# Seven loads per expert pair moved from SyncE's DMA queue to ScalarE's

**Profiler page.** The page is one execution under the profiler, slowest core; times in us unless marked ns, Lnnn a source line. Parts: engine busy times, 40 slices in busy tenths (PEclk is TensorE's granted clock), DMA queues, the critical chain, the costliest instruction groups (busy, mean ns, idle before and its releaser), DMA issues.

```text
span 1825.8 us, 29249 instructions
## 1 busy us (share of the span) xinstructions
PE 1677.3 (92%) x10064; PEld 1007.6 (55%) x10064; DVE 1336.0 (73%) x2270; ACT 986.7 (54%) x1548; POOL 637.9 (35%) x596
## 2 busy tenths in 40 slices
PE   7999998887899999999999899999999998999977
PEld 2666665542464656465655555555656464645446
DVE  4899998765768676767777777777686877686724
ACT  3444444344565656556565566665656565656542
POOL 1455544610233333323243333333333233333234
PEclk9999999977999999999999999999999999999887
DMA  2455555755657575656566655657565667573431
GB/s 88 173 191 203 180 188 210 187 136 118 143 134 168 135 184 122 161 140 179 126 164 139 155 133 156 164 127 176 147 167 137 140 155 172 122 169 81 161 103 37
DMA packets 152871, 272.72 MB, mean 149 GB/s; under 512 B 24356, under 2 KB 63908, under 8 KB 150436
## 3 DMA queue, kind: packets, MB, share of 16 engines
q1 hardware_dynamic: 152740, 271.04, 57.1%
HBM read 164.54 MB, written 46.66 MB: 116 GB/s over the span
## 4 chain that ended last, share of the span: by engine, by line
PE 55%; DVE 16%; DMA 13%; issue 6%; ACT 5%; SPq 2%; POOL 2%; ACTq 0%; DVEq 0%; POOLq 0%
PE b_shared L1263 10%; DMA z_turned<-o_raw 8%; PE b_shared L1247 7%; PE b_st L1194 7%; PE b_o L1209 7%; DVE neg_max L1562 6%; PE a_bank L301 5%; PE b_max L1172 5%; PE a_scores L275 4%; DMA stack<-shift 2%; ACT prob_b L1396 2%; PE b_shared L1222 2%; DMA z_scratch<-rz_turned 1%; PE b_shared L1156 1%; PE b_shared L1146 1%
## 5 line engine op out<-in xcount | busy, mean ns | idle before, releaser
L1562 DVE TENSOR_REDUCE neg_max<-b_max 128x2 f32<-128x1024 f32 x507 | 620.3, 1223 | 288.7 <-PE b_max L1172 283.8
L1396 ACT ACTIVATE prob_b<-b_st 128x1024 f32<-128x1024 f32 x512 | 526.2, 1028 | 475.7 <-PE b_st L1194 474.5
L1446 POOL TENSOR_TENSOR rstd_b<-var_eps_b,minus_half 128x1 f32<-128x1 f32 x128 | 91.3, 713 | 564.2 <-DVE var_eps_b L1568 564.2
L1194 PE MATMUL b_st<-stack 49*128 49x512 f32 x1024 | 261.2, 506 | 23.8 <-DMA stack<-shift 13.8
L1209 PE MATMUL b_o<-prob_b,v_aug 128*32 128x512 f32 x2048 | 281.2, 622 | 0.1
L1172 PE MATMUL b_max<-stack 48*128 48x512 f32 x1014 | 232.5, 454 | 39.6 <-DVE neg_max L1562 36.7
L1194 PEld LDWEIGHTS b_st<-stack 49*128 49x128 f32 x1024 | 98.4, 187 | 240.8 <-ACT prob_b L1396 109.1
L1439 POOL TENSOR_TENSOR hid_parts<-hid_full,hid_parts 128x512 fp32r<-128x512 f32 x128 | 169.1, 1322 | 153.0 <-ACT hid_full L1380 153.0
L1263 PE MATMUL b_shared<-w,hid_parts 128*128 128x256 f32 x1536 | 202.3, 286 | 5.7 <-DVE act_parts L1593 4.8
L1263 PEld LDWEIGHTS b_shared<-w,hid_parts 128*128 128x128 f32 x1536 | 188.7, 191 | 23.0 <-issue 21.7
L1172 PEld LDWEIGHTS b_max<-stack 48*128 48x128 f32 x1014 | 99.0, 191 | 99.4 <-DVE neg_max L1562 82.0
(11 more groups left out here) (126 smaller groups left out, 2085.2 us busy)
## 6 DMA issues: line engine op xcount, KB each, us to landing
stack<-qk_parts SPq DMA_DIRECT2D x384, 128.0 KB, 5.7
w_a<-w_scratch SPq DMA_DIRECT2D x32, 1024.0 KB, 5.7
w<-w_scratch SPq DMA_DIRECT2D x64, 512.0 KB, 5.5
w_scratch<-w_parts SPq DMA_DIRECT2D x48, 512.0 KB, 3.7
w_b<-w_scratch SPq DMA_DIRECT2D x16, 1024.0 KB, 6.8
w_full<-in_w_all SPq DMA_DIRECT2D x48, 256.0 KB, 3.9
rows<-in_rows SPq DMA_DIRECT2D x16, 768.0 KB, 5.3
x2T_scratch<-x2T_parts_a SPq DMA_DIRECT2D x8, 1024.0 KB, 4.4
```

Of the source, the lines that this page charges most:

```text
L1194: last = pe.matmul(st_banks[:, k, :], k_stack[stack_rows(h, 1), h // 2, kc * P:(kc + 1) * P], q_stack[stack_rows(h, 1), h // 2, :], start= ...
L1396: act.activation(prob[:, s % RING, :, :].rearrange("p n q -> p (n q)"), st_banks[:].rearrange("p n q -> p (n q)"), ACT.Exp).then_inc(prob_ ...
L1562: dve.tensor_reduce(neg_max[:, g, qc, half:HG:2], max_banks_of(n, m)[:], X, ALU.max, negate=True).then_inc(max_done, 1)
```

**Starting point.**

| what | value |
|---|---|
| median of 3 runs | 1828.26 us (1828.09 to 1831.88) |
| profiled execution: its own time, its span | 1827.56 us, 1825.8 us |
| TensorE busy | 1677.3 us (92%) |
| VectorE busy | 1336.0 us (73%) |
| ScalarE busy | 986.7 us (54%) |
| GpSimd busy | 637.9 us (35%) |
| mean granted TensorE clock | 0.963 |
| DMA, queue q1 (all of SyncE's) | 271.04 MB, 57.1% of 16 engines |

**Task.**

```python
x = x + xattn(layernorm(x), ctx, ctx, W_q, W_k, W_v, W_o)        # 16 heads, 64 keys
h = layernorm(x)
gate = h.mean(1) @ gate_w.T + gate_b                             # top 2 of 4 experts
def encoder_layer(x, e):                                         # 16 heads of 16, 512 keys
    q, k, v = split(x @ in_proj_w[e].T + in_proj_b[e], 3)
    o = softmax(q @ k.T / 4) @ v
    x = layernorm(x + o @ out_proj_w[e].T + out_proj_b[e])       # ln1
    ff = relu(x @ lin1_w[e].T + lin1_b[e]) @ lin2_w[e].T + lin2_b[e]
    return layernorm(x + ff)                                     # ln2
out = x + sum over the 2 chosen experts of gate weight * encoder_layer(h, e)
```

**Modification.** The loads of `rows`, `w_2` (four pieces), `w_out` and `x2` move out of SyncE's program into ScalarE's, at steps 3, 6, 10, 12 and 18 of each pair. ScalarE reads the expert's number from SBUF into a register for them, twice per pair. Their waits move with them. In the last, short pass the same loads are issued behind the last copy of `o_raw`.

```diff
+    keep["index_in"], keep["first_in"] = index_in, first_in
+W_2_LOADED, W_OUT_LOADED = (3, 6, 10, 12), 18
         def sync(sp, gates):
-            def load_w_out(e): ...
-            def load_rows(e): ...
-            def load_w_2(e, k): ...
-            def load_x2(n): ...
             def iteration(i, before, left):
-                e_here = expert_of(i, before == 0)
+                if left == 1:
+                    e_here = expert_of(i)
...
                         store_sums(i - 2)
-                    load_rows(e_last)
-                    load_w_2(e_last, 0)
                     gather_o(i - 1, 3)
-                    load_w_2(e_last, 1)
                     inverses_out(i - 1, 1)
                     inverses_back(i - 1, 1)
                 shift_rows(i, 1)
...
-                if before:
-                    load_w_2(e_last, 2)
...
                 gather_o(i, 0)
-                if before:
-                    load_w_2(e_last, 3)
                 shift_rows(i, 2)
...
-                if before:
-                    taken(i, PROJ + 3)
-                load_w_out(e_here)
-                load_x2(i)
                 gather_o(i, 1)
...
             def main():
                 in_order(iteration)(sp)
-                e_last = expert_of(PAIRS - 1)
                 gather_o(PAIRS - 1, 3)
-                sp.wait_ge(acc_ready, (PAIRS - 1) * T)
-                load_rows(e_last)
                 inverses_out(PAIRS - 1, 1)
                 inverses_back(PAIRS - 1, 1)
-                for k in range(4):
-                    load_w_2(e_last, k)
...
         def scalar(act, gates):
+            def expert_of(i, first=False):
+                return act.value_load((first_index if first else index)[:, bass.ds(i, 1)], min_val=0, max_val=E - 1)
+            # load_w_out, load_rows, load_w_2, load_x2: as they were, with act.dma_start
+            def loads(i, s, before):
+                if before and s in W_2_LOADED:
+                    if s == W_2_LOADED[0]:
+                        if before == 1:
+                            act.wait_ge(keep["index_in"], DMA)
+                        e_last[0] = expert_of(i - 1)
+                        if before >= 2:
+                            act.wait_ge(acc_ready, (i - 1) * T)
+                        load_rows(e_last[0])
+                    load_w_2(e_last[0], W_2_LOADED.index(s))
+                if s == W_OUT_LOADED:
+                    if before:
+                        act.wait_ge(slot_taken[bank_of(PROJ + 3)], slot_count(i, PROJ + 3))
+                    else:
+                        act.wait_ge(keep["first_in"], DMA)
+                        for t in range(T):
+                            act.wait_ge(of_a.tile_stored[t], B * 2 * DMA + DMA)
+                        for k in range(2):
+                            act.wait_ge(of_a.piece_out[k], B * 3 * DMA)
+                    load_w_out(expert_of(i, before == 0))
+                    load_x2(i)
...
                     if before:
                         of_last_pair(i, s)
+                    loads(i, s, before)
                     if left > 1:
                         for u in QK_HIGH.get(s, ()):
                             high_part(i + 1, u)
...
             def main():
                 in_order(iteration)(act)
                 take_o(PAIRS - 1, GROUPS - 1)
+                e = expert_of(PAIRS - 1)
+                act.wait_ge(acc_ready, (PAIRS - 1) * T)
+                load_rows(e)
+                for k in range(4):
+                    load_w_2(e, k)
```

More of the change, by code:

```diff
@@ L929, in load_x2T @@
                     "o p h c n -> p (o h) c n")).then_inc(x2T_in, DMA)
-            def load_w_out(e):
-                sp.dma_start(w_out[:].bitcast(F32), whole(pieces, e)[:, 3].rearrange(
-                    "o p h (c n) -> p (o h) c n", c=C)).then_inc(w_out_in, DMA)
             def load_w_1(e, half):
@@ L938, in load_w_1 @@
                     sp.dma_start(b_hid[:], whole(dram["b_hid"], e).rearrange("o p n -> p (o n)")).then_inc(w_1_in[0], DMA)
[L940 to L948, removed]
             def load_sums(n):
@@ L1325, in scalar, with whole, load_w_out, load_rows @@
         def scalar(act, gates):
+            def expert_of(i, first=False):
+                return act.value_load((first_index if first else index)[:, bass.ds(i, 1)], min_val=0, max_val=E - 1)
+            def whole(src, e):
+                return src[bass.ds(e, 1)]
+            pieces = w_dram.rearrange("(e k) p h n -> e k p h n", k=PIECES)
+            def load_w_out(e):
+                act.dma_start(w_out[:].bitcast(F32), whole(pieces, e)[:, 3].rearrange(
+                    "o p h (c n) -> p (o h) c n", c=C)).then_inc(w_out_in, DMA)
+            def load_rows(e):
+                act.dma_start(rows[:], whole(dram["rows"], e).to_broadcast([P, 6, D])).then_inc(rows_in, DMA)
+            def load_w_2(e, k):
+                act.dma_start(w_2[:, :, 2 * k:2 * k + 2, :].bitcast(F32), whole(pieces, e)[:, 8 + k].rearrange(
+                    "o p h (m n) -> p (o h) m n", m=2)).then_inc(w_2_in, DMA)
+            def load_x2(n):
+                act.dma_start(x2[:], x2_dram[bass.ds(n // TOPK, 1)].rearrange("o (t p) d -> p (o t) d", p=P)).then_inc(x2_in, DMA)
+            def loads(i, s, before):
[19 more added lines that the diff above has]
+                    load_x2(i)
+            e_last = [None]
             def slot(i, n):
```

**Forecast.** The prediction took TensorE, busy 92% of the span, as the main bound. Minus 12 us of shift-row wait, minus 13 of clock and plus 13 of ScalarE issuing gave minus 12: 1816 us, between 1794 and 1841.

**Effect.** New time over old: 1.0202, so slower.

The kernel after takes 1863.42 us (median of 4 runs, 1862.61 to 1870.92). Beside it the kernel before took 1829.12 us. The ratio is 1.0202, with a 95% interval of 1.0181 to 1.0224: the change makes the kernel slower by about 2%.

What follows compares the result with a forecast made beforehand.

Steps and rivals of the forecast that it cites:

- TensorE bounds the stage: Expert stage: mostly bound by TensorE, busy 92% of the span, so the change acts only on its waits or through ScalarE.
- the chain that the change acts on ends in the shift row: Gather, inverse sums and their store end in the shift row the scores await: 1.63 us once, 13.8 us over the run.
- the sums come about 2.5 us sooner: Gather of the sums: with the loads issued after it from another queue, z_turned comes about 2.5 us sooner.
- most of the 13.8 us of waiting for the shift row goes, minus 12 us: Scores waiting for the shift row: most of that 13.8 us wait over the run goes, minus 12 us.
- Fewer waits give back clock, 1 us for each of the 13 waits, minus 13 us: Matmuls behind the shift-row wait: shorter without the lower clock level, 1 us at each of 13 waits, minus 13 us.
- ScalarE pays 13 us for issuing: ScalarE issues: 0.7 us on each of 15 pairs at w_out and x2, 0.2 at rows and first w_2 piece; plus 13.
- The way to the slower side: ScalarE issues nothing beside activations: both steps lose over 2 us per pair, about 1840 us; slower overall had chance 0.33.

**Why the prediction was wrong.**

The main cause of the loss is the moment at which the loads are issued, not the queue and not ScalarE. At the start of each pair a chain of small transfers runs: the sums of the exponentials are gathered (`z_turned`), their inverses stored (`z_scratch`), and behind them goes the shift row (`stack<-shift`), for which the scores of step 8 wait. Rows and the first piece of w_2 moved from ahead of that gather to behind it, and the second piece to just ahead of the shift row. There they share the DMA engines with the store (3.32 us instead of 2.02, as means over pairs 1 to 14) and with the shift row (4.08 instead of 3.14). TensorE waited 39.1 us for the shift row instead of 13.8. Behind the longer waits the granted clock fell in 13 of pairs 1 to 14 instead of 2, so that the next two steps took 5.06 us instead of 3.76. With all pieces of w_2 put behind the shift row, still on ScalarE's queue, the kernel took 0.9956 times the time of before; with these loads back near their old moments, on ScalarE's queue, 1.0019; with nearly the new moments on SyncE's single queue, 1.0268.

The prediction's steps in turn:

- *TensorE bounds the stage, and the chain that the change acts on ends in the shift row.* Right: the growth of a pair lies between step 7 and the end of step 9.
- *The loads of rows and w_2 come after the gather, so the sums come about 2.5 us sooner.* The direction was right, the size was not: inversion started 4.07 us after the gather's issue instead of 4.90. VectorE inverts at a fixed place in its own order, so an earlier landing mostly shortened its wait (23.6 us became 11.0 over the run); of the pair's time it took 0.32 us, in step 6.
- *So most of the 13.8 us of waiting for the shift row goes, minus 12 us.* This step failed. The prediction priced one link of the chain without the loads and took the links behind it as they were. But the loads had not gone; they stood between the first link and the last. The store and the shift row lost 1.30 and 0.94 us against the 0.83 gained, and the wait grew by 25.3 us. The term was also too large from the start: 4.5 of the 13.8 us are one wait at the first step of the first pair, where none of these loads stands ahead, so 9.3 us could go at most.
- *Fewer waits give back clock, 1 us for each of the 13 waits, minus 13 us.* That the wait and the clock go together was right, and with the sign of the wait it turned: steps 8 and 9 grew by 1.31 us per pair, 18 us over 14 pairs. The size failed: it was read off one pair, and that pair is one of two, among pairs 1 to 14, in which the clock fell in the kernel before. In the other twelve the two steps took 3.50 us, so the mean of 3.76 left only some 3.6 us to win over 14 pairs. Where the loads were out of the way, with w_2 behind the shift row, the clock fell in no pair.
- *ScalarE pays 13 us for issuing.* It paid nothing that shows: the step that issues w_out and x2 took 3.26 us against 3.25, as its issues ran while activations were running; the step with rows and the first piece grew by 0.36 us and gave it back in the next.
- *The way to the slower side: ScalarE issues nothing beside its activations, about 1840 us.* The time, 1863.42 us, came out beyond it, and by another way.
- Not in the prediction: the last pass. There the rows had stood behind the gather and the pieces of w_2 behind the inverses; issued at once, they cost its gather, store and return 4.4 us together.

Loads issued from ScalarE's queue slowed a transfer of SyncE's: the store took 3.32 us instead of 2.02. The Trainium skill, "DMA: Bandwidth & Descriptors", section "Issuing engines are not separate DMA queues", says that DMAs issued from different engines run on the same 16 DMA engines and interleave. The trace agrees with these two numbers.

What stays open: why nearly the same moments cost a little more on one queue (1.0268 against 1.0202). In that run `rz_b` and the shift row also stood behind SyncE's own added wait, 0.52 us per pair, which makes 7 us over 14 pairs by estimate; the last two pieces of w_2 lay elsewhere too, and the last pass had kept its old order. Why the clock stayed up in one pair behind a wait of 2.36 us and fell in another behind 1.22 us is open as well.

**What to carry to other kernels.**

Moving a load to another queue also moves it in time, and the second is what to price: list the small transfers that something waits for, and see which of them the load will now share the DMA engines with. Price a wait over all its places, not from the one on the screen: the pair read here before the change lost its clock, and twelve of 14 did not. In a chain of small transfers, a load taken from in front of one link must land somewhere; put it behind the last link, unless a consumer needs it sooner, as the rows here were. A program line on an engine does not fix an issue's moment: in a run here ScalarE's sequencer issued a DMA 0.6 us before the copy ahead of it in the program began.

**What the runs showed of the hardware.**

- ScalarE's sequencer runs ahead of its activations: w_out was issued at 1044.97 us while an activation begun at 1044.96 ran, and in another run a piece of w_2 was issued at 997.33 us, ahead of a copy that stands before it in the program and began at 997.94.
- An 8 KB transfer feels what else is in flight: with the DMA engines at 72 GB/s in the 4 us ahead of step 8's scores the scores began 3.14 us after the issue of the shift row, and at 188 GB/s 4.08 us (kernel before and after, means over pairs 1 to 14).
- Short waits of TensorE can be followed by a low clock. In the kernel after, behind waits of 1.91 to 2.79 us, the mean granted clock of the next 6 us was 0.50 to 0.72 in 13 of 14 pairs (0.50 is the lower of its two levels throughout) and 1.00 in one; in the kernel before, behind waits of 0 to 1.19 us, it was 1.00 in all twelve pairs, and 0.68 and 0.54 behind 1.22 and 1.63 us.
